# Edge stage of a two-layer graph network: shared message memory, run weighting on ScalarE, PSUM layout in three banks

### What does this kernel compute?

```python
# layer 0: message of an edge, summed over its target
h = concat([x[src], x[dst]]) @ W1.T + b1
h = relu(batchnorm(h)) @ W2.T + b2
x = layernorm(x + segment_sum(relu(batchnorm(h)), dst))
# layer 1: attention of two heads over both directions of each edge, and a self edge
q = relu(src_vec @ Wq + bq)              # src_vec = [x[i], time]
k = relu(tgt_vec @ Wk + bk)              # tgt_vec = [x[j], edge feature, edge time]
v = tgt_vec @ Wv + bv
att = sum(q * k, -1) * SCALE
e = exp(att - segment_max(att, i)[i])
out = segment_sum(e / segment_sum(e, i)[i] * v, i)
```

### Which lines change?

`msg_t` and `h1` now lie in one piece of memory; only what `h1` does not cover is filled with zeros, in `setup`, and the fill ahead of the third pass is gone. In the edge stage four chunks of 384 columns lie one behind the other in three PSUM banks, so matmuls are cut where a bank ends; the relu'd target side `ftr` is one PSUM tile instead of two SBUF tiles; the weighing of a run is done by ScalarE in 64 instructions spread over three groups of a turn; DVE sums a run with one reduction instead of three halvings and a reduction, one turn later, and the run is held in two buffers in turn, with the loop unrolled by two turns. The three last blocks are still weighed on DVE.

```diff
 # setup
+                sp.wait_ge(blank_ok, 1)
+                sp.dma_start(d.rest, blank[:, :]).then_inc(blank_out, 16)
+                sp.wait_ge(blank_out, 16)
...
+                g.memset(blank[:, :], 0.0).then_inc(blank_ok, 1)
 # l0_third_ordered
-                g.memset(blank[:, :, :], 0.0).then_inc(blank_ok, 1)
...
-                act.wait_ge(blank_ok, 1)
-                rows_of = d.msg_of[1][0:EP, :].rearrange("(p j r) f -> p j r f", p=P, r=BLANK_ROWS)
-                for j in range(CG * 7):
-                    act.dma_start(rows_of[:, j, :, :], blank[:, :, :]).then_inc(blank_out, 16)
 # l1_edges_ordered
-        ftr = [sb(f"ftr{p}", [P, CG, 2 * D]) for p in range(2)]
...
-        ps = [pb(f"ps{p}", [P, CG, BANK]) for p in range(2)]
+        ps = [pb(f"ps{p}", [P, CG, 3 * D]) for p in range(2)]
+        ftr = pb("ftr", [P, CG, 2 * D])
...
                     for c in range(CG):
-                        last = nc.tensor.matmul(ps[p % 2][:, c, 0:3 * D], pick[p][:, c * P:(c + 1) * P], win[p][:, :],
-                                                start=False, stop=True, skip_group_check=True)
+                        for a, b in in_banks(c, 0, 3):
+                            last = nc.tensor.matmul(ps[p % 2][:, c, a * D:b * D], pick[p][:, c * P:(c + 1) * P],
+                                                    win[p][:, a * D:b * D], start=False, stop=True,
+                                                    skip_group_check=True)
 # DVE, block behind: the weighing as before is kept for the last blocks only
-                    for x in range(2):
-                        half = slice(x * RUN // 2, (x + 1) * RUN // 2)
-                        nc.vector.tensor_tensor(
-                            run[q][:, half, 0:D].rearrange("p s (h f) -> p s h f", h=HEADS),
-                            run[q][:, half, 0:D].rearrange("p s (h f) -> p s h f", h=HEADS),
-                            weight[:, half, :].unsqueeze(3).to_broadcast([P, RUN // 2, HEADS, DK]),
-                            ALU.mult).then_inc(weighed, 1)
...
-                    v.wait_ge(weighed, n * 2)
-                    for x, s in enumerate((RUN // 2, RUN // 4, RUN // 8)):
-                        step(v, nc.vector.tensor_tensor(run[q][:, 0:s, 0:D], run[q][:, 0:s, 0:D],
-                                                        run[q][:, s:2 * s, 0:D], ALU.add), halved, (n - 1) * 3 + x + 1)
-                    step(v, nc.vector.tensor_reduce(part[:, :], run[q][:, 0:RUN // 8, 0:D].rearrange("p s f -> p f s"),
-                                                    X, ALU.add), part_ok, n)
+                    v.wait_ge(weighed, n)
                     v.wait_ge(old_ok, n)
+                    step(v, nc.vector.tensor_reduce(part[:, :], run[q][:, :, 0:D].rearrange("p s f -> p f s"), X,
+                                                    ALU.add), part_ok, n)
...
-                    step(v, nc.vector.scalar_tensor_tensor(prod[:, :, :], fs[p % 2][:, :, :], 0.0, ftr[p % 2][:, :, :],
+                    step(v, nc.vector.scalar_tensor_tensor(prod[:, :, :], fs[p % 2][:, :, :], 0.0, ftr[:, :, :],
                                                            ALU.max, ALU.mult), prod_ok, n)
 # ACT
+                def run_weigh(n, q, slots):
+                    act.wait_ge(weight_ok, n * 2)
+                    for s in slots:
+                        for h in range(HEADS):
+                            values = run[q][:, s, h * DK:(h + 1) * DK]
+                            last = nc.scalar.activation(values, values, ACT.Copy, scale=weight[:, s, h:h + 1])
...
-                        if not (first(i) and p < 2):
-                            act.wait_ge(prod_ok, n - 2)
+                        if not (first(i) and p == 0):
+                            act.wait_ge(prod_ok, n - 1)
...
+                        if behind and p > 0:
+                            run_weigh(i - LATE + 1, 1 - q, range((p - 1) * RUN // 3, p * RUN // 3))
 # memory
-    d.h1, d.up, d.x1 = scratch("h1", D, EP), scratch("up", EP + SLOTS, D), scratch("x1", NP_, D)
-    d.msg_of = [scratch("msg_s", EP + RUN, MSG_W), scratch("msg_t", EP + RUN, MSG_W)]
+    shared = scratch("shared", (EP + RUN) * MSG_W)
+    d.h1 = shared[0:D * EP].rearrange("(f e) -> f e", e=EP)
+    d.rest = shared[D * EP:(EP + RUN) * MSG_W].rearrange("(p n) -> p n", p=RUN)
+    d.up, d.x1 = scratch("up", EP + SLOTS, D), scratch("x1", NP_, D)
+    d.msg_of = [scratch("msg_s", EP + RUN, MSG_W), shared.rearrange("(e f) -> e f", f=MSG_W)]
```

More of the change, by code:

```diff
@@ L52, in turns_after @@
     for i in range(early):
-        body(i)
-    with eng.Fori(early, count) as i:
-        body(i)
+        body(i, i % 2, i // 2)
+    with eng.Fori(0, (count - early) // 2) as j:
+        body(j * 2 + early, 1, j + early // 2)
+        body(j * 2 + early + 1, 0, j + early // 2 + 1)
 def first(i):
@@ L985, in l0_third_ordered @@
     LAG_UP, LAG_PART = 2, 3
-    BLANK_ROWS = EP // P // (CG * 7)
     with ctx:
@@ L1555, in l1_edges_ordered @@
     T = GROUPS // R
-    LATE = 3
+    FETCH, LATE, SUM = 2, 3, 4
+    EARLY = 5
     LAST_BLOCK = (N - 1) // P
@@ L1646, in fetch, with fetch_behind, body @@
                                          bass.IndirectOffsetOnAxis(ap=at[q][:, 0:1], axis=0)).then_inc(run_in[q], 16)
-                def fetch_behind(i):
+                def fetch_behind(i, q):
                     for p in range(R):
                         hold(g, stored[p], i * 16, passed)
[L1652 to L1656, removed]
+                    if not (isinstance(i, int) and i < SUM):
+                        hold(g, part_ok, i - FETCH - 1, passed)
+                    fetch(i - FETCH, q)
+                def body(i, q, pair):
                     for p in range(R):
@@ L1661, in body @@
                             scatter((p - AH) % R, n - AH)
-                    if not (isinstance(i, int) and i < LATE - 1):
-                        fetch_behind(i)
-                turns_after(g, LATE, T, body)
+                    if not (isinstance(i, int) and i < FETCH):
+                        fetch_behind(i, q)
+                turns_after(g, EARLY, T, body)
                 for n in range(GROUPS - AH, GROUPS):
@@ L1669, in _ @@
                     g.wait_ge(stored[p], 16 * T)
[L1670 to L1674, removed]
+                for b in range(T - FETCH, LAST_BLOCK + 1):
+                    g.wait_ge(part_ok, b - 1)
+                    fetch(b, b % 2)
                 for p in range(R):
@@ L1680, in _, with opens, in_banks @@
                 pe.wait_ge(w_in, 32)
+                per_bank = BANK // D
+                def opens(c, part):
+                    return (c * 3 + part) % per_bank == 0
+                def in_banks(c, a, b):
+                    cut = [x for x in range(a + 1, b) if opens(c, x)]
+                    return zip([a] + cut, cut + [b])
                 def join(p, n):
@@ L1698, in body @@
                             nc.tensor.matmul(ps[p % 2][:, c, 0:D], ft[p][:, c * P:(c + 1) * P], wt[:, :],
-                                             start=True, stop=False, skip_group_check=True)
-                            last = nc.tensor.matmul(ps[p % 2][:, c, D:3 * D], fe[p][:, c * P:(c + 1) * P], we[:, :],
-                                                    start=False, stop=False, skip_group_check=True)
+                                             start=opens(c, 0), stop=False, skip_group_check=True)
+                            for a, b in in_banks(c, 1, 3):
+                                last = nc.tensor.matmul(ps[p % 2][:, c, a * D:b * D], fe[p][:, c * P:(c + 1) * P],
+                                                        we[:, (a - 1) * D:(b - 1) * D], start=opens(c, a), stop=False,
+                                                        skip_group_check=True)
                         last.then_inc(mm, 1)
@@ L1755, in run_weigh @@
                                             ALU.add).then_inc(state_ok, 1)
-                def run_sum(b, n, q):
-                    v.wait_ge(weighed, n * 2)
-                    for x, s in enumerate((RUN // 2, RUN // 4, RUN // 8)):
-                        step(v, nc.vector.tensor_tensor(run[q][:, 0:s, 0:D], run[q][:, 0:s, 0:D],
-                                                        run[q][:, s:2 * s, 0:D], ALU.add), halved, (n - 1) * 3 + x + 1)
-                    step(v, nc.vector.tensor_reduce(part[:, :], run[q][:, 0:RUN // 8, 0:D].rearrange("p s f -> p f s"),
-                                                    X, ALU.add), part_ok, n)
+                def run_weigh(q):
+                    for x in range(2):
+                        half = slice(x * RUN // 2, (x + 1) * RUN // 2)
+                        last = nc.vector.tensor_tensor(
+                            run[q][:, half, 0:D].rearrange("p s (h f) -> p s h f", h=HEADS),
+                            run[q][:, half, 0:D].rearrange("p s (h f) -> p s h f", h=HEADS),
```

(43 more changed lines are left out.)

19 lines of the change are left out of this document (9 added, 10 removed).

### What does the profiler show before the change?

The page is one execution under the profiler, slowest core; times in us unless marked ns, Lnnn a source line. Parts: engine busy times, 40 slices in busy tenths (PEclk is TensorE's granted clock), DMA queues, the critical chain, the costliest instruction groups (busy, mean ns, idle before and its releaser), DMA issues. The chain is left out here.

```text
span 4808.5 us, 71423 instructions
## 1 busy us (share of the span) xinstructions
PE 3759.1 (78%) x14335; PEld 2370.2 (49%) x14335; DVE 3251.0 (68%) x7860; ACT 1443.4 (30%) x2607; POOL 2780.3 (58%) x2708
## 2 busy tenths in 40 slices
PE   4877777787819996688787878887778888857995
PEld 2666555563319994344444444444444444423443
DVE  4777777776716775456666666666666666668996
ACT  1666666665504443211111111111111111110001
POOL 1777777771001113677777777777777777761110
PEclk8777888878959998777777777777777777768997
DMA  5777777776694443677777776777777777757773
GB/s 159 190 192 189 194 192 191 192 194 249 215 425 154 131 131 118 180 209 209 223 207 224 207 226 206 230 217 213 220 210 222 210 226 209 223 179 293 303 302 98
DMA packets 542275, 1005.03 MB, mean 209 GB/s; under 512 B 132753, under 2 KB 336786, under 8 KB 525586
## 3 DMA queue, kind: packets, MB, share of 16 engines
q0 software_dynamic: 115040, 475.92, 31.3%
q1 hardware_dynamic: 344690, 361.70, 27.5%
q10 hardware_dynamic: 82496, 166.91, 9.3%
HBM read 772.44 MB, written 231.75 MB: 209 GB/s over the span
## 5 line engine op out<-in xcount | busy, mean ns | idle before, releaser
L1632 POOL DMA_INDIRECT edgeso_rows<-tn,edgeso_idx x784 | 892.1, 1138 | 247.2 <-issue 238.1
L1639 POOL DMA_INDIRECT msg_s<-edgeso_msg,edgeso_to x784 | 878.2, 1120 | 246.3 <-issue 238.2
L679 POOL DMA_INDIRECT firsto_gs<-ta,firsto_idx x784 | 769.3, 981 | 308.4 <-issue 223.4
L1698 PE MATMUL edgeso_ps<-edgeso_wt,edgeso_ft 64*128 64x128 f32 x1568 | 496.3, 407 | 418.4 <-ACT edgeso_msg L1851 399.0
L1700 PE MATMUL edgeso_ps<-edgeso_we,edgeso_fe 128*128 128x256 f32 x1568 | 773.8, 587 | 0.0
L1687 PE MATMUL edgeso_ps<-edgeso_win,edgeso_pick 128*128 128x384 f32 x1568 | 739.2, 630 | 40.6 <-DVE edgeso_msg L1797 40.5
L1698 PEld LDWEIGHTS edgeso_ps<-edgeso_wt,edgeso_ft 64*128 64x128 f32 x1568 | 310.3, 246 | 831.8 <-issue 722.3
L1846 ACT ACTIVATE edgeso_ftr<-edgeso_ps 128x512 f32<-128x512 f32 x392 | 212.7, 595 | 1463.6 <-PE edgeso_ps L1687 1463.1
L1795 DVE TENSOR_TENSOR edgeso_fs<-edgeso_ps,edgeso_rows 128x1024 f32<-128x1024 f32 x196 | 239.3, 1221 | 527.5 <-DMA edgeso_rows<-tn,edgeso_idx 473.3
L1687 PEld LDWEIGHTS edgeso_ps<-edgeso_win,edgeso_pick 128*128 128x128 f32 x1568 | 411.8, 264 | 331.4 <-issue 232.6
L719 PEld LDWEIGHTS firsto_ps<-ident,firsto_gs 128*128 128x128 f32 x1568 | 259.2, 244 | 366.7 <-DMA firsto_gs<-ta,firsto_idx 330.2
(11 more groups left out here) (262 smaller groups left out, 6039.9 us busy)
## 6 DMA issues: line engine op xcount, KB each, us to landing
msg_t<-thirdo_blank ACTq DMA_DIRECT2D x28, 1820.0 KB
msg_t<-edgeso_msg ACTq DMA_DIRECT2D x196, 260.0 KB, 2.4
firsto_keyrow<-rowf SPq DMA_DIRECT2D x196, 256.0 KB
h<-firsto_h ACTq DMA_DIRECT2D x196, 256.0 KB
second_h<-h SPq DMA_DIRECT2D x98, 512.0 KB, 4.8
thirdo_h<-h SPq DMA_DIRECT2D x196, 256.0 KB, 2.7
edgeso_fe<-in_fe SPq DMA_DIRECT2D x196, 256.0 KB
edgeso_win<-tn SPq DMA_DIRECT2D x196, 192.0 KB
```

The costliest lines, as they stand in the source:

```text
L679: g.indirect_dma_start(gs[k][:, c, :], None, d.ta, bass.IndirectOffsetOnAxis(ap=idx[k][:, c:c + 1], axis=0)).then_inc(got[k], 16)
L1632: g.indirect_dma_start(rows[p][:, c, :], None, d.tn, bass.IndirectOffsetOnAxis(ap=idx[p][:, c:c + 1], axis=0)).then_inc(got[p], 16)
L1639: g.indirect_dma_start(d.msg_of[0], bass.IndirectOffsetOnAxis(ap=to[p][:, c:c + 1], axis=0), msg[0][p][:, c, :], None).then_inc(put[p], 16)
L1698: nc.tensor.matmul(ps[p % 2][:, c, 0:D], ft[p][:, c * P:(c + 1) * P], wt[:, :], start=True, stop=False, skip_group_check=True)
```

### What were the times without the change?

| | before |
|---|---|
| median of 3 executions | 4809.94 us (4796.91 to 4814.52) |
| the profiled execution | 4810.19 us, span 4808.5 us |
| PE busy | 3759.1 us (78%) |
| DVE busy | 3251.0 us (68%) |
| POOL busy | 2780.3 us (58%) |
| ACT busy | 1443.4 us (30%) |
| edge stage, first gather to last dot products | 1966.7 to 4293.4 us |

### What was predicted before the run?

The prediction took ScalarE's issue of fills ahead of the third pass and GpSimd in the edge stage as the bounds. It summed 4810 - 90 - 165 = 4555 us, 8 times in 10 between 4440 and 4700 us.

### What happened to the run time?

Run time went down by 4.6%.

The changed kernel takes 4578.68 us (median of 4 runs, 4564.31 to 4616.63) against 4805.97 us (4 runs, 4796.91 to 4814.52): a ratio of 0.954, 95% interval 0.9478 to 0.9601. It is 227 us faster.

A forecast was written before the change was run, and what follows sets the result against it.

The forecast's parts named there:

- The fill on the path: Ahead of the third pass: issuing 28 fills holds ScalarE up to 95.7 us; removal, less 5 us in setup, gives about -90 us.
- GpSimd as the limit of the stage: Edge stage: GpSimd's gathers and scatters with the issue between them fill 2264 us of some 2325 us, hardly waiting for data.
- 249 us of gathers and scatters made longer by operands in SBUF: Edge stage: DVE's two-operand SBUF instructions stretch 784 gathers and scatters each from 0.97 us to means of 1138 and 1120 ns.
- 165 of the 249 us reach the time: Edge stage: 165 us of the stretching is gained, as PE at its present clock is the near next limit.
- ScalarE's 64 small weighings fit into its idle time: Edge stage: the weighing moved to ScalarE was taken to fit its idle time, with no term in the sum.
- The way to a slower end: Edge stage: strided reduction and ScalarE's weighings delay a group's join by 8 us in 49 turns, about 5110 us; slower: 0.05.

### Why was the prediction right, and where a step of it failed?

The forecast was 4555 us with a range of 4440 to 4700 us; 4578.68 us were measured. The main cause of the outcome is twofold: the fill ahead of the third pass is off the path, which alone brings 98.6 us, and GpSimd, which set the pace of the edge stage, is no longer slowed down by DVE instructions with both operands in SBUF, which shortened that stage by 135.1 us although 256.4 us of GpSimd's busy time went. That the total came out 24 us off is in part luck, as the fill brought more than its term and the stage less.

- **The fill on the path, forecast -90 us: right, with its parts off.** With shared memory and no fill put alone into the kernel before, the time went from 4811.72 to 4713.11 us. The term was ScalarE's wait of 95.7 us less 5 us for a small fill in setup. Only 85.44 us of that wait were the issue of the fills; the first relu of the pass came 83.7 us sooner after the last one of the second pass. The small fill gave back 0.5 us at most (first gather of layer 0 at 93.8 instead of 93.3 us). The pass itself lasted 16.6 us less (400.2 against 416.8 us), which the sum had left out.
- **GpSimd as the limit of the stage: right.** Its gathers, scatters and fetches with their issue fill the stage, and it waits 30.4 us for data. With half of PE's joins left out of the kernel before (two of four chunks get no target rows), the time was 4801.41 against 4811.72 us. PE's clock fell from 0.74 to 0.61 and took up most of what was left out, but DVE's wait for the joined sums fell from 225.4 to 42.5 us, and the stage was only 12.4 us shorter.
- **249 us of gathers and scatters made longer by operands in SBUF: right in size and cause.** They lost 248.0 us, and with the fetches 256.4 us. Each source, put back alone into the changed kernel, brings its part of GpSimd's busy time back: the product's second operand in SBUF 56.8 us, the weighing on DVE 129.6 us, the halvings 69.3 us, together 255.7 us.
- **165 of the 249 us reach the time, the rest being lost as PE could not follow at its present clock: the step that failed.** The stage gained 135.1 us, and the reason given was for the most part the wrong one. What took the gain back was DVE's sum of a run, in the first group of each turn: DVE stood still 121.7 us in all for ScalarE's weighings, then summed for 7.8 us in one instruction, ahead of the next scores and the next group. With the sum moved one group later (and a wait of ScalarE for its own last weighing, without which its weights would be overwritten too early), the kernel took 4478.95 us, 100 us less, and GpSimd's waits for data went from 184.1 to 59.6 us. The stage was then 245.6 us shorter than before the change, and PE followed, at a granted clock that went from 0.74 before to 0.77 and 0.80. With the sum by halvings, at the old place, the kernel took 4527.40 us, 51 us less. Leaving out half of the joins of the changed kernel shortened the stage by 40 us, so PE had come nearer to the path. Which part of the 100 us is the standing still, and which the 383.1 us of summing ahead of the scores, wasn't taken apart.
- **"ScalarE's 64 small weighings fit into its idle time": wrong in what it left out.** They fit, 716.7 us with 983.1 us of idle time left ahead of the relus, and PE waits no longer for ScalarE with them than without (336.7 against 336.8 us); but it is their end that DVE's sum waits for. So the move of the weighing had brought little: undone alone, the time is 4599.78 us, 21 us more, within the spread.
- **The way to a slower end** was that the long reduction and the weighings hold up a group in each turn, by 8 us, a size for which no row was given. It did come about, at some 2 us a turn (100 us that moving the sum gave back, over 49 turns).
- **Left out:** the last blocks, outside the loop, where the sum of 7.8 us stands open on the path: 59.9 instead of 49.8 us between the stages, and 50.1 us with the sum by halvings.

What the parts bring does not add up: the fill's part alone in the kernel before is worth 98.6 us, product and weighing, undone alone in the changed kernel, 75 and 21 us, and the single reduction costs 51. What remains of the 227 us is in how they act together, and wasn't taken apart; nor were the layout in three banks, which makes room for the product's operand in PSUM, the run's second buffer, and the 45 loads of a ScalarE table of 1.28 us that are gone, probably with the loop's new form, and stood in PE's wait for ScalarE (336.7 us instead of 399.0).

### What carries over to other kernels?

Where GpSimd issues indirect transfers and sets the pace, look for DVE instructions with two operands in SBUF beside its long instructions: one operand in PSUM, which cost DVE nothing here (1.22 us for the product either way), took the contention away. When work moves to another engine, ask who waits for its end, and put that consumer so late that nothing is left to wait for: here the place of one instruction was worth 100 us, nearly half as much as the whole change. A busy PE at a low granted clock is no sign of a limit. Take work away from it, and look at who still waits for its results, as the clock can take up what was left out.

### What did the runs show of the hardware?

- PE's busy time hardly depended on its work in a stage that another engine paced: with a quarter of the columns of the edge stage's matmuls left out, the three groups took 1914.4 us against 1914.5 in the changed kernel, while the granted clock between 2000 and 4000 us went from 0.77 to 0.62, that is more of the stretch at 1.2 GHz and less at 2.4 GHz.
- A gather or scatter of 0.95 us takes 1.71 us beside a product of 1.22 us, and 2.22 us beside a weighing of two times 2.29 us, that reads two operands from SBUF; beside the same product with one operand in PSUM it stays at 0.95 us. The reduction of 7.82 us, with one operand in SBUF, left it at 0.95 us too. In the Trainium skill, GPSIMD Engine Reference, section "1. Specifications", the SBUF interfaces of GpSimd are given as shared with VectorE, with contention for DVE instructions with two SBUF inputs; that fits both.
- A reduction over values 520 bytes apart was slow for its size: 512 elements, four to each of 128 sums, took 1061 ns, where 512 elements side by side, 64 to each of eight sums, took 681 ns. The reduction of 4096, 32 to a sum, took 7.82 us, 1.91 ns each. No run tells the distance from the number of sums. Three halvings and a short reduction did the same sum in 5.3 us (206.5 + 52.0 us over 49).
- ScalarE's small weighings (128x64) have a duration of 345 ns, yet 22 of them end 5.35 us after the first starts, so one follows the other by 0.24 us.
